# Four expert chunks a turn instead of five, projections in the score banks, and a shorter threshold step

### Which function is being tuned?

```python
def entmax15(x):                       # rows of 256 scores, 8 heads
    x = (x - max(x)) / 2
    tau_star = ...                     # so that sum(clip(x - tau_star, 0)**2) == 1
    return clip(x - tau_star, 0) ** 2

x = x + memory_attention(layernorm(x)) # below
x = x + ffn(layernorm(x))              # causal attention, 16 heads, then experts

def memory_attention(h):
    xi = layernorm(h) @ Wq.T
    for _ in range(3):
        w = entmax15(einsum(xi, K) * beta)
        xi = einsum(w, V)
    return xi @ Wo.T

def experts(t):                        # 16 experts of 176, top 6, and a shared one of 352
    hh = silu(t @ g.T) * (t @ u.T)
    return sum_e(cw[t, e] * (hh @ d.T)) + shared(t)
```

### What does the change do?

`SLOTS` becomes 4: turns 0 to 5 carry four chunks each, and chunk 24 comes after the last turn, between the transposes of tiles 2 and 3. The projections write to banks 0 and 1, and wait for the weights of two heads at a time. GpSimd's relus compute max(R − tau, 0) instead of max(min(R, big), tau), so tau itself and the correction of the means are no longer computed. The Hermite step is reordered: the reciprocal is of step × mean, once, and one reciprocal goes.

```diff
-SLOTS = 5
-SMALL_OPS = 54
-BIG = 3e38
+SLOTS = 4
+SMALL_OPS = 42
+TINY = 1e-30
@@ gpsimd
-                        last = pool.tensor_scalar(r[:, i, j, e, :], R[:, pair[i], j, e, :], BIG, tau[:, i, 2 * j + e:2 * j + e + 1],
-                                                  ALU.min, ALU.max)
+                        last = pool.tensor_scalar(r[:, i, j, e, :], R[:, pair[i], j, e, :], neg_tau[:, pair[i], 2 * j + e:2 * j + e + 1], 0.0,
+                                                  ALU.add, ALU.max)
...
-                    chunk(slot(s, pair, 0) - 1)
                     chunk(slot(s, pair, 0))
...
+            chunk(CH - 1)
@@ tensor
             def project(t):
-                pe.wait_ge(m.wT_ready, b * (NS * 4) + (4 * nth(STEPS - 1, t - t % 2 + 1) + 4))
+                if t < 2:
+                    pe.wait_ge(m.R_ready, b * (NS * 4) + (NS * 4 + 2))
+                else:
+                    pe.wait_ge(m.x_ready, b * TB + (t - 1))
                 for u in range(MH):
+                    if u % 2 == 0:
+                        pe.wait_ge(m.wT_ready, b * (NS * 4) + (4 * nth(STEPS - 1, t) + u // 2 + 1))
                     for c in range(NC):
-                        last = pe.matmul(ps[2 + t % 2][:, 0:D], wT[:, t, u, c, :], fold["O"][:, u, c, :],
+                        last = pe.matmul(ps[t % 2][:, 0:D], wT[:, t, u, c, :], fold["O"][:, u, c, :],
...
-                    down(slot(s, pair, EVALS) - 1)
-                    up(slot(s, pair, EVALS))
-            if beside:
-                down(STEPS * 2 * SLOTS - 1)
-            for t in PAIRS[1]:
-                transpose_r(t, STEPS - 1)
-            for t in PAIRS[1]:
-                project(t)
+            transpose_r(PAIRS[1][0], STEPS - 1)
+            down(CH - 2)
+            up(CH - 1)
+            transpose_r(PAIRS[1][1], STEPS - 1)
+            project(PAIRS[1][0])
+            down(CH - 1)
+            project(PAIRS[1][1])
@@ vector
-                if k > 0:
-                    there = slice(2 * ACT_DUOS, MH)
-                    dve.tensor_tensor(mean[:, :, there], mean[:, :, there], neg_tau[:, pair[0]:pair[0] + 2, there], ALU.add).then_inc(m.small_done, 1)
-                    dve.wait_ge(m.small_done, small_n.value(b, small_n.more()))
...
-                dve.wait_ge(m.small_done, small_n.value(b, small_n.more()))
-                dve.tensor_scalar(tau[:, :, :], nt, -1.0, None, ALU.mult).then_inc(m.tau_ready, 1)
@@ hermite, its chain after the change (waits left out)
+  w = (step + TINY) * mean;  z = 2 * mean + before;  u = s2_before - q
+  w = 1 / w;                 z = z * step
+  num = (q - 1) * w;         u = -1.5 * u + z
+  w = num * w;               z = w * u
+  z = max(z + 1, 0.5);       z = 1 / z
+  den = (z + 1) * num;       step = 0.25 * den * step
+  neg_tau = neg_tau - step / MN
@@ vector, a turn and the end
                     first_sums(pair, s, 0)
-                    chunk(slot(s, pair, 0) - 1)
                     first_sums(pair, s, 1)
...
             final(PAIRS[1][0], STEPS - 1)
+            chunk(CH - 1)
+            output(PAIRS[1][:1])
             if beside:
                 experts.result(dve)
-            output(PAIRS[1])
+            output(PAIRS[1][1:])
```

More of the change, by code:

```diff
@@ L677, in memory_attention @@
         neg_tau = tile("neg_tau", [P, TB, MH])
-        tau = tile("tau", [P, 2, MH])
         bn = tile("bn", [P, 2, 2, DUOS, 6])
         s2 = tile("s2", [P, 2, 2, MH])
-        sq, den, num, step, inv, u, w, z = (tile(n, [P, 2, MH]) for n in ("sq", "den", "num", "step", "inv", "u_m", "w_m", "z_m"))
+        sq, den, num, step, u, w, z = (tile(n, [P, 2, MH]) for n in ("sq", "den", "num", "step", "u_m", "w_m", "z_m"))
         ident = consts[0]
@@ L776, in transpose_r @@
                                 pe.wait_ge(m.cwT_ready, b)
-                        elif s == STEPS - 1 and t == 2 and u < 4:
-                            pe.wait_ge(m.x_ready, b * TB + 2)
                         else:
@@ L1004, in move @@
                 if k == 0:
-                    dve.tensor_scalar(nt, change, -by, None, ALU.mult).then_inc(m.small_done, 1)
+                    dve.tensor_scalar(nt, change, -by, None, ALU.mult).then_inc(m.tau_ready, 1)
                 else:
-                    dve.scalar_tensor_tensor(nt, change, -by, nt, ALU.mult, ALU.add).then_inc(m.small_done, 1)
-                dve.wait_ge(m.small_done, small_n.value(b, small_n.more()))
-                dve.tensor_scalar(tau[:, :, :], nt, -1.0, None, ALU.mult).then_inc(m.tau_ready, 1)
+                    dve.scalar_tensor_tensor(nt, change, -by, nt, ALU.mult, ALU.add).then_inc(m.tau_ready, 1)
             def newton(pair, k):
@@ L1028, in hermite @@
                 before = bn[:, 1 - k % 2, :, :, :].rearrange("p i j (e q) -> p i (j e) q", e=2)[:, :, :, 1]
+                dve.scalar_tensor_tensor(w[:, :, :], step[:, :, :], TINY, mean, ALU.add, ALU.mult).then_inc(m.small_done, 1)
+                w_at = small_n.more()
                 dve.scalar_tensor_tensor(z[:, :, :], mean, 2.0, before, ALU.mult, ALU.add).then_inc(m.small_done, 1)
                 z_at = small_n.more()
-                dve.tensor_tensor(w[:, :, :], step[:, :, :], mean, ALU.mult).then_inc(m.small_done, 1)
-                w_at = small_n.more()
                 dve.tensor_tensor(u[:, :, :], s2[:, 1 - k % 2, :, :], q, ALU.subtract).then_inc(m.small_done, 1)
                 small_n.more()
+                dve.wait_ge(m.small_done, small_n.value(b, w_at))
+                dve.reciprocal(w[:, :, :], w[:, :, :]).then_inc(m.small_done, 1)
+                w_at = small_n.more()
                 dve.wait_ge(m.small_done, small_n.value(b, z_at))
@@ L1038, in hermite @@
                 dve.wait_ge(m.small_done, small_n.value(b, w_at))
-                dve.tensor_tensor(w[:, :, :], w[:, :, :], w[:, :, :], ALU.mult).then_inc(m.small_done, 1)
-                w_at = small_n.more()
+                dve.scalar_tensor_tensor(num[:, :, :], q, -1.0, w[:, :, :], ALU.add, ALU.mult).then_inc(m.small_done, 1)
+                num_at = small_n.more()
                 dve.wait_ge(m.small_done, small_n.value(b, z_at))
@@ L1043, in hermite @@
                 u_at = small_n.more()
-                dve.wait_ge(m.small_done, small_n.value(b, w_at))
-                dve.tensor_scalar(w[:, :, :], w[:, :, :], 1e-30, None, ALU.max).then_inc(m.small_done, 1)
+                dve.wait_ge(m.small_done, small_n.value(b, num_at))
+                dve.tensor_tensor(w[:, :, :], num[:, :, :], w[:, :, :], ALU.mult).then_inc(m.small_done, 1)
                 w_at = small_n.more()
[L1047 to L1055, removed]
-                dve.tensor_tensor(z[:, :, :], w[:, :, :], u[:, :, :], ALU.mult).then_inc(m.small_done, 1)
[L1057 to L1061, removed]
+                dve.wait_ge(m.small_done, small_n.value(b, max(u_at, w_at)))
+                dve.tensor_tensor(z[:, :, :], w[:, :, :], u[:, :, :], ALU.mult).then_inc(m.small_done, 1)
+                dve.wait_ge(m.small_done, small_n.value(b, small_n.more()))
                 dve.tensor_scalar(z[:, :, :], z[:, :, :], 1.0, 0.5, ALU.add, ALU.max).then_inc(m.small_done, 1)
@@ L1067, in hermite @@
                 dve.wait_ge(m.small_done, small_n.value(b, small_n.more()))
[L1068 to L1071, removed]
+                dve.scalar_tensor_tensor(step[:, :, :], den[:, :, :], 0.25, step[:, :, :], ALU.mult, ALU.mult).then_inc(m.small_done, 1)
+                dve.wait_ge(m.small_done, small_n.value(b, small_n.more()))
+                move(pair, k, step[:, :, :], 1.0 / MN)
             def update(pair, k):
@@ L1092, in output @@
                     dve.wait_ge(m.out_done, b * TB + (t + 1))
-                    dve.tensor_tensor(x_all[:, b * TB + t, :], x_all[:, b * TB + t, :], ps[2 + t % 2][:, 0:D], ALU.add).then_inc(m.x_ready, 1)
+                    dve.tensor_tensor(x_all[:, b * TB + t, :], x_all[:, b * TB + t, :], ps[t % 2][:, 0:D], ALU.add).then_inc(m.x_ready, 1)
             for t in PAIRS[0]:
@@ L1109, in _ @@
                     if last_s >= 0:
-                        dve.wait_ge(m.small_done, small_n.value(b, small_n.n))
+                        dve.wait_ge(m.tau_ready, b * (STEPS * 2 * EVALS) + turn(s, pair) * EVALS)
                         dve.nop(nofuse=True)
@@ L1139, in _ @@
                     update(pair, 3)
-            dve.wait_ge(m.small_done, small_n.value(b, small_n.n))
+            dve.wait_ge(m.tau_ready, b * (STEPS * 2 * EVALS) + STEPS * 2 * EVALS)
             dve.nop(nofuse=True)
             final(PAIRS[1][0], STEPS - 1)
+            chunk(CH - 1)
+            output(PAIRS[1][:1])
             if beside:
                 experts.result(dve)
-            output(PAIRS[1])
+            output(PAIRS[1][1:])
             for tally in (act_n, pool_n, stats_n, small_n, max_n):
```

### What does the profiler show before the change?

How to read it: one execution, slowest core, us unless ns; L and a number is a source line. 1 busy time by engine, 2 the same in 40 slices (tenths; PEclk the granted TensorE clock), 3 DMA queues, 4 the chain that set the end, 5 groups by cost and what they waited for, 6 DMA issues and landing times. The chain is left out here.

```text
span 2275.3 us, 32819 instructions
## 1 busy us (share of the span) xinstructions
PE 1940.4 (85%) x9330; PEld 1552.6 (68%) x9330; DVE 1368.2 (60%) x3720; ACT 1042.7 (46%) x2461; POOL 676.6 (30%) x1040
## 2 busy tenths in 40 slices
PE   5664579998899978998899978999899887999898
PEld 4553466777677765776777766777677765776777
DVE  4799945442888855441888873442688884444211
ACT  1475624442565543441556552443355653444111
POOL 0345413330243312430233431332033330342022
PEclk9878689999999989999999988999999997999899
DMA  2222211101233202110232301110122301110164
GB/s 95 90 87 99 73 41 45 35 28 36 77 109 99 75 10 79 35 35 12 77 102 98 105 13 65 41 35 7 65 93 98 114 27 62 40 35 21 40 203 158
DMA packets 75828, 151.08 MB, mean 66 GB/s; under 512 B 9328, under 2 KB 36720, under 8 KB 75696
## 3 DMA queue, kind: packets, MB, share of 16 engines
q1 hardware_dynamic: 65328, 139.04, 18.6%
q10 hardware_dynamic: 10368, 10.49, 1.4%
HBM read 134.16 MB, written 15.34 MB: 66 GB/s over the span
## 5 line engine op out<-in xcount | busy, mean ns | idle before, releaser
L722 POOL TENSOR_SCALAR r_True<-R_True,tau_True 128x256 f32<-128x256 f32 x432 | 197.6, 476 | 324.1 <-DVE tau_True L1009 324.1
L399 PE MATMUL bank<-tT_hi,wgu 128*128 128x512 f32 x800 | 286.1, 418 | 6.1 <-DMA wgu<-wgu_split 4.5
L982 DVE BATCH_NORM_STATS2 bn_True<-r_True 128x6 f32<-128x512 f32 x432 | 271.6, 693 | 10.9 <-ACT r_True L871 10.1
L382 POOL TENSOR_TENSOR act_g<-act_g,cwB 128x512 f32<-128x512 f32 x88 | 111.9, 1272 | 459.2 <-ACT act_g L417 459.2
L1194 POOL TENSOR_SCALAR prob_rest<-prob_rest,rinv_rest 128x128 f32<-128x128 f32 x192 | 135.8, 724 | 321.8 <-DVE rinv_rest L1361 321.8
L871 ACT ACTIVATE r_True<-R_True,neg_tau_True 128x256 f32<-128x256 f32 x432 | 180.0, 501 | 105.3 <-DVE tau_True L1009 105.3
L760 PE MATMUL bank<-fold_G,wT_True 128*128 128x256 f32 x768 | 174.8, 381 | 17.0 <-ACT R_True L860 17.0
L409 PE MATMUL bank<-wd,hidden 128*128 128x256 f32 x800 | 186.9, 379 | 1.2 <-DVE hidden L425 1.2
L399 PEld LDWEIGHTS bank<-tT_hi,wgu 128*128 128x128 f32 x800 | 152.5, 191 | 42.9 <-DMA wgu<-wgu_split 4.9
L760 PEld LDWEIGHTS bank<-fold_G,wT_True 128*128 128x128 f32 x768 | 144.7, 190 | 42.9 <-ACT R_True L860 22.2
L409 PEld LDWEIGHTS bank<-wd,hidden 128*128 128x128 f32 x800 | 151.9, 190 | 22.9 <-issue 1.6
(11 more groups left out here) (302 smaller groups left out, 4073.9 us busy)
## 6 DMA issues: line engine op xcount, KB each, us to landing
wgu<-wgu_split SPq DMA_DIRECT2D x100, 512.0 KB, 3.4
wqkv_rest<-in_wqkv SPq DMA_DIRECT2D x48, 384.0 KB, 3.1
wgu_split<-parts SPq DMA_DIRECT2D x25, 512.0 KB, 2.8
wd<-in_wd SPq DMA_DIRECT2D x100, 128.0 KB, 3.5
cwB<-cw_dram SPq DMA_DIRECT2D x32, 256.0 KB, 4.0
whole<-in_wgu SPq DMA_DIRECT2D x25, 256.0 KB, 3.3
wqkv_first<-in_wqkv SPq DMA_DIRECT2D x16, 384.0 KB, 3.0
wo_rest<-in_wo ACTq DMA_DIRECT2D x3, 2048.0 KB, 10.7
```

Of the source, the lines that this page charges most:

```text
L382: pool.tensor_tensor(self.act_g[:, n % 2, :], self.act_g[:, n % 2, :], self.cwB[:, n % BUFS, :], ALU.mult).then_inc(m.weighted_ready, 1)
L399: last = pe.matmul(self.ps[bank[which]][:, :], self.wgu[:, n % BUFS, w, which, c, :], t[:, c, :], start=(i == 0), stop=(i == len(terms) - 1))
L722: last = pool.tensor_scalar(r[:, i, j, e, :], R[:, pair[i], j, e, :], BIG, tau[:, i, 2 * j + e:2 * j + e + 1], ALU.min, ALU.max)
L982: dve.bn_stats(bn[:, k % 2, i, j, :], r[:, i, j, :, :].rearrange("p e n -> p n e")).then_inc(m.stats_done, 1)
```

### How long did it take before?

| what | value |
| --- | --- |
| device time, median of 3 runs (lowest to highest) | 2277.17 us (2277.08 to 2277.78) |
| the profiled execution: its own time / its span | 2277.09 us / 2275.3 us |
| busy share: PE, DVE, ACT, POOL | 85%, 60%, 46%, 30% |
| PE on gate and up with `tT_lo` (L399, x400) | 159.1 us busy, mean 398 ns |
| GpSimd's search relus (L722, x432) | 197.6 us busy, mean 476 ns |
| tau written (L1009), batch 0: first and last start | 82.0 and 304.1 us |
| granted PE clock, 765 to 815 and 815 to 850 us | 0.93 and 0.85 |
| DVE busy in tenths, slices 2 to 6 of 40 (57 to 341 us) | 7 9 9 9 4 |

### Faster or slower?

New time over old: 1.0815, so slower.

| kernel | device time, median (lowest to highest) | ratio to the kernel before, 95% interval |
| --- | --- | --- |
| before | 2277.48 us (2277.08 to 2278.04) | |
| changed | 2463.72 us (2458.68 to 2466.31) | 1.0815 (1.0796 to 1.0834) |

What follows compares the result with a forecast made beforehand. It took TensorE and VectorE as both nearly full in full turns of batches 1 to 3, TensorE as setting the last turn. Terms: −8.5 us in batch 0, −0.9 in each of three batches, about −11: 2266 us, range 2246 to 2284.

Steps and rivals of the forecast that it cites:

- GpSimd's relus keep their cost: In the threshold search: GpSimd's rewritten relus were taken to cost the same as before, so no term was given to them.
- Turns 1 to 4 go from 44.4 to about 40 us: Batches 1 to 3: one chunk less saves 0.6 us of VectorE's hidden product and most waits; 18 us gained for four.
- The last turn loses 17 us: Batches 1 to 3: four chunks, 25 us of TensorE, beside 16 us of projections make the turn 52 us; 17 us lost.
- The tail loses 2 us: After the last turn: chunk 24 costs 6 us but partly fills waits between transposes; 2 us lost.
- 1.4 us a turn, all on VectorE's path: Search steps: Hermite shortens about 0.4 us, Newton steps 0.2 and 0.4; batch 0's six turns give back 8.5 us.
- My strongest way to the other side: Batches 1 to 3: last turn 60 us, turns 1 to 4 at 42; 16 us lost each, about 2300 us; slower 0.16.

### Why was the prediction wrong?

I forecast 2266 us and a small gain; the kernel took 2463.72 us, 186 us more than before. Its cause is the new relu on GpSimd. I split the loss along a chain of kernels: the changed one, the same with a fast pair of operations in GpSimd's relu, that one with the chunks and projections back in their old places, and the kernel before.

**The main cause: the relu on GpSimd, 159.5 us.** The failed step is the sentence that GpSimd's relus keep their cost. On 128x256 elements, add −tau then max with zero takes 1144 ns, where min then max took 476. With the changed kernel's every instruction in place and only this pair exchanged for min and max (which leaves out GpSimd's half of the relu, so the result is not the reference's), it took 2304.23 us instead of 2463.72. The relu alone, put into the kernel before, took it to 2467.01 us in one execution. I had counted neither a price nor a rival for it, because both forms are one instruction with two operations. The cost shows because GpSimd was busy for only 30% of the span but stands inside the search: a turn has three evaluations after the first, each waits for eight relus, and eight in a row go from 3.6 to 9.0 us. Before, VectorE started an evaluation's last sum 0.6 to 3.7 us after GpSimd's last relu, so only that much of the added 5.3 us was hidden; in the changed kernel it starts 0.03 or 0.04 us after it in all 72 evaluations. In batch 0 a turn went from 38.8 to 48.8 us, in batches 1 to 3 a full turn from 44.4 to between 49.1 and 50.5.

The Trainium skill, GPSIMD Engine Reference, section 3.1, states a cost by the number of operations: up to two per element are bound by reading and writing, at 1.03 cycles an element. By that rule both pairs cost the same; the trace disagrees, with 1144 against 476 ns for two operations each, and the measurement decides.

**The places of the chunks, 31.5 us.** With the fast pair and the short steps, five chunks a turn and the projections in their old banks took 2272.75 us, four chunks and the new banks 2304.23.
- *Turns 1 to 4 go from 44.4 to about 40 us* failed. With four chunks and the fast pair they took 44.4 us again. The fifth chunk had stood at the turn's end, where TensorE otherwise waits 4 us for the threshold, so what was taken away was not on the path. And the gap let TensorE's granted clock fall: 0.64 in the first 8 us of the next turn, between its two levels of 1.2 and 2.4 GHz on average, against 1.00 with five chunks. The first 16 transposes took 3.8 us, and the new scores came 7.8 us after the turn's start, as with five chunks. With 7 products of no use in the gap the clock stayed at 1.00, the scores came after 6.1 us, a turn took 42.7 us on average (the four from 601.03 to 771.84), and the kernel 2282.10 us in place of 2304.23. So the lower clock cost some 22 us, and even without it a turn does not reach 40 us. That the clock follows how busy TensorE has just been is also what the Trainium skill says (TensorE: Matmul & The Clock Gate, What's actually happening); here the trace agrees.
- *The last turn loses 17 us* was right in mechanism and too large in size: with the fast pair it took 47.9 us in batch 1, against 34.7 us with five chunks a turn, 13.2 us lost (12.8 and 14.8 in batches 2 and 3). I sized a chunk at 6.3 us from busy times, but neighbouring products overlap and a chunk takes 4.5 us from start to start; the last gate and up ended 39 us into the turn, not 45.
- *The tail loses 2 us* was nearly nothing: from the start of the tail to the last projection's sum 28.0 us in place of 27.9 in batch 1. The projections did run faster, at a granted clock of 1.00 and 7.07 us for each in the last turn, against 16.25 us for both at 0.86.
- Batch 0, for which I expected nothing of the places, gained 5.6 us: its six turns took 218.0 us with four slots and 223.6 with five. The fifth splitting of weights on GpSimd had run beside VectorE's last search step, where small VectorE operations took up to 1.25 us in place of 0.18; that made up 5.3 us.

**The short steps, 4.1 us gained.** *1.4 us a turn, all on VectorE's path* was wrong in its size and in its second half. The Hermite step did fall from 3.1 to 2.7 us, but batch 0's turns gave back 4.9 us (228.5 to 223.6) and not 8.5, turn 0 of batch 1 gave 0.4 us, and turns 1 to 4 of batch 1 took 177.5 us both before and with the short steps: the steps were shorter there, but the turns did not follow. The net of 4.1 us also holds something that no run separates: from batch 1's last projection sum to batch 2's first sums, where both kernels run the same program, the kernel before took 247.8 us and the one with the short steps 251.3.

The terms 159.5 + 31.5 − 4.1 = 186.9 us agree with the 186.2 measured because they are differences along one chain of kernels; that is no check of their own. They also depend on the order. The slow relu put into the kernel before costs 190.6 us, and all the rest then changes almost nothing (3.3 us less, against executions of the changed kernel from 2458.68 to 2466.31). Without the relu's cost the same change would still have ended on the slower side, by 28 us (2304.23 against 2276.43 beside it). My strongest way to the other side, at 2300 us, had that size by luck in part: it took the last turn at 60 us and turns 1 to 4 at 42, where 47.9 and 44.4 us were measured with the fast pair.

### What carries over to other kernels?

An engine that is idle for most of the span can still be inside the loop that sets the time: before an instruction there is rewritten, time the new form on that engine at its own shape, even if it has as many operations as the old. A piece of work can be moved away for a gain only if it stood on the path: here a chunk that filled a gap of TensorE freed nothing when it went, four of them cost some 13 us where no gap was, and the gap that was left cost clock. Sizes of TensorE work should be read from start to start in the timeline, not from busy times. Where two engines work side by side, look also for short operations that take several times their usual length: here they were a few small VectorE steps beside a large GpSimd operation.

### What did the runs show of the hardware?

- GpSimd's price for an operation of two steps depends on which two. On 128x256 f32: min then max 477 to 481 ns, multiply then multiply 487 ns; add then max 1144 ns, add then add 1160, multiply then max 1153, max then add 1153, max then max 1149, add alone 931, and add then max with two immediates 1070. Which of the two operands was the threshold and which a constant made no difference to min and max (481 and 477 ns). What the two fast pairs share stays open.
- An idle of 4 us on TensorE at the end of a turn was followed by a stretch of 8 us at a granted clock of 0.64; with 3.2 us of unused products in it, leaving about 0.9 us idle, the clock stayed at 1.00, and the kernel was 22 us faster for 105 more products.
- VectorE operations on 128x16 elements that read two tensors took 0.47 to 1.25 us in place of some 0.18 us beside GpSimd's splitting of weights (a cast of 0.6 us and a 128x512 operation on two tensors of 1.3 us), and each ended within 0.04 us of the end of the GpSimd operation. It happened five times in batch 0 of the kernel before, 4.4 us in all, and seven times with the short steps and five slots, 5.3 us in all.
